# A graph layer's mixing steps with the projection placed behind the attention products

### What is the reference?

```python
msgs = edge_val[:, None] * X[edge_col]                    # aggregation
h = segment_sum(msgs, edge_row, N_NODES); gnn = h @ W.T + b

q, k, v = split(x @ Wqkv.T);  q, k = elu(q) + 1, elu(k) + 1      # mixing, 8 heads
kv, ksum = sum over nodes of k * v, and of k
z  = 1 / (q . ksum + 1e-6)
x1 = layer_norm(q kv z + x, ln1_g, ln1_b)
h  = gelu(x1 @ W1.T + b1)
mix = layer_norm(h @ W2.T + b2 + x1, ln2_g, ln2_b)

x = x + gnn + mix
x = x + ffn(layernorm(x))                                 # top 2 of 8 experts
```

### Which lines change?

In the second loop `b_project(i - 1)` stands behind pair p + 4 (so behind five pairs and `b_attend(i + 1)`), in place of behind two pairs. In the last step, which is written out, `b_project(PAIRS - 1)` stands behind four pairs in place of two, and `b_project(PAIRS)` one pair later. The programs of the other engines are unchanged.

```diff
             def b_step(i, following):
                 p = b_at(i)
-                pairs(p, p + 2)
-                b_project(i - 1, (0, 1))
-                pairs(p + 2, p + 4)
+                pairs(p, p + 4)
                 b_attend(i + 1, following)
                 pairs(p + 4, p + 5)
+                b_project(i - 1, (0, 1))
                 b_transpose(i, (0, 1))
                 pairs(p + 5, p + B_PAIRS)
                 b_hidden(i, (0, 1))
...
             b_step(PAIRS - 1, (0,))
             p = b_at(PAIRS)
-            pairs(p, p + 2)
+            pairs(p, p + 4)
             b_project(PAIRS - 1, (0, 1))
-            pairs(p + 2, p + 5)
+            pairs(p + 4, p + 5)
             b_transpose(PAIRS, (0,))
             pairs(p + 5, p + 6)
             b_hidden(PAIRS, (0,))
-            pairs(p + 6, p + 8)
+            pairs(p + 6, p + 9)
             b_project(PAIRS, (0,))
-            pairs(p + 8, COLS // 2)
+            pairs(p + 9, COLS // 2)
```

### What did one profiled run look like?

The page is one execution under the profiler, slowest core; times in us unless marked ns, Lnnn a source line. Parts: engine busy times, 40 slices in busy tenths (PEclk is TensorE's granted clock), DMA queues, the critical chain, the costliest instruction groups (busy, mean ns, idle before and its releaser), DMA issues.

```text
span 945.4 us, 14104 instructions
## 1 busy us (share of the span) xinstructions
PE 783.1 (83%) x4346; PEld 636.9 (67%) x4346; DVE 688.2 (73%) x1991; ACT 394.5 (42%) x952; POOL 603.5 (64%) x668
## 2 busy tenths in 40 slices
PE   4898679869779687878888788878888687999997
PEld 4687567657667465656655566667666536999996
DVE  8796688898897455555555588989888576766686
ACT  1674725636636032323222334233342236666551
POOL 3783687777777477777777777777777400333452
PEclk9998798898899899999998899999999788999999
DMA  8120232222224334343434343434343801000000
GB/s 245 57 84 1 68 89 81 77 78 79 80 78 80 83 101 123 100 125 100 126 102 124 106 122 110 127 104 129 104 127 103 75 0 56 13 23 24 23 29 32
DMA packets 40147, 80.04 MB, mean 85 GB/s; under 512 B 10195, under 2 KB 22920, under 8 KB 40072
## 3 DMA queue, kind: packets, MB, share of 16 engines
q0 software_dynamic: 22272, 60.85, 24.4%
q1 hardware_dynamic: 17800, 18.29, 6.2%
HBM read 72.63 MB, written 6.48 MB: 84 GB/s over the span
## 4 chain that ended last, share of the span: by engine, by line
PE 25%; DVE 16%; POOL 16%; issue 10%; ACT 2%; DVEq 1%; DMA 0%; POOLq 0%; ACTq 0%
POOL ARENA L673 15%; PE bank L1943 14%; DVE X L1237 6%; PE bank L1738 4%; DVE ARENA L1225 2%; PE bank L1912 1%; PE bank L1590 1%; PE bank L1849 1%; DVE TX L1330 1%; PE bank L1706 1%; DVE TX L1335 1%; DVE ST L1336 1%; ACT XS L865 1%; PE bank L1860 1%; DVE ST L1350 1%
## 5 line engine op out<-in xcount | busy, mean ns | idle before, releaser
L673 POOL DMA_INDIRECT ARENA<-xg_rows,ARENA x464 | 449.6, 969 | 152.0 <-issue 134.2
L1738 PE MATMUL bank<-ARENA 128*128 128x256 f32 x928 | 255.3, 415 | 82.5 <-DVE X L1237 48.4
L1237 DVE TENSOR_TENSOR X<-bank,X 128x256 f32 x464 | 194.9, 420 | 167.0 <-PE bank L1738 139.9
L1738 PEld LDWEIGHTS bank<-ARENA 128*128 128x128 f32 x928 | 179.7, 204 | 135.6 <-issue 54.0
L1225 DVE TENSOR_SCALAR ARENA<-iota,ARENA 128x128 f32<-128x128 f32 x464 | 166.5, 364 | 0.1
L1706 PE MATMUL bank<-OIA,ASA 128*128 128x128 f32 x728 | 100.3, 303 | 13.0 <-DVE ASA L1163 6.1
L1706 PEld LDWEIGHTS bank<-OIA,ASA 128*128 128x128 f32 x728 | 98.1, 219 | 19.2 <-issue 7.9
L787 ACT ACTIVATE LD<-iota,LANE 128x128 f32<-128x128 f32 x260 | 78.1, 389 | 3.6 <-PE bank L1706 3.3
L959 ACT ACTIVATE HF<-bank,FB 128x262 f32<-128x262 f32 (+1 forms) x96 | 47.0, 490 | 43.5 <-PE bank L1943 22.1
L661 POOL TENSOR_TENSOR ASA<-LHA,EPC 128x832 f32<-128x832 f32 x28 | 44.5, 1589 | 21.9 <-DVE LHA L1148 21.6
L700 POOL TENSOR_TENSOR XN<-XN,B2C 128x256 f32<-128x256 f32 x25 | 18.9, 754 | 60.9 <-DVE B2C L1520 60.9
(11 more groups left out here) (293 smaller groups left out, 1475.2 us busy)
## 6 DMA issues: line engine op xcount, KB each, us to landing
ARENA<-xg_rows,ARENA POOLq DMA_INDIRECT x464, 2.8
FW1A<-in_exp_w SPq DMA_DIRECT2D x8, 512.0 KB, 3.9
xg_rows<-XGS SPq DMA_DIRECT2D x12, 256.0 KB, 2.1
out<-YO SPq DMA_DIRECT2D x24, 128.0 KB, 1.7
X<-in_x SPq DMA_DIRECT2D x1, 1664.0 KB, 12.3
X<-in_x SPq DMA_DIRECT2D x1, 1536.0 KB, 7.9
FW<-in_exp_w SPq DMA_DIRECT2D x2, 512.0 KB, 4.4
QKVW<-in_qkv_wT SPq DMA_DIRECT2D x1, 768.0 KB
```

The source lines that it names most:

```text
L673: pool.indirect_dma_start(RING[:, at, :], None, xg_dram, bass.IndirectOffsetOnAxis(ap=SIX[:, c:c + 1], axis=0)).then_inc(gathered[at // HA ...
L1237: V.tensor_tensor(xt, pair_bank(pair)[:, half * C:(half + 1) * C], xt, ALU.add).then_inc(x_added, 1)
L1738: ins = T.matmul(pair_bank(pair)[:, u * C:(u + 1) * C], SEL[:, t % 2 * HAND + k, :], RING[:, h * HAND + k, :], start=True, stop=True)
```

### What were the times without the change?

| what | before |
|---|---|
| median of 3 runs | 942.71 us (942.09 to 945.6) |
| the profiled execution's own time | 947.15 us |
| its span | 945.4 us |
| mean granted TensorE clock | 0.937 |
| TensorE matmul busy | 783.1 us (83%) |
| VectorE busy | 688.2 us (73%) |
| GpSimd busy | 603.5 us (64%) |
| ScalarE busy | 394.5 us (42%) |
| GpSimd's gathers (L673) | 464, busy 449.6 us, mean 969 ns, idle before them 152.0 us |
| TensorE's pairs (L1738) | 928 matmuls, busy 255.3 us |

### What did the forecast say?

TensorE and VectorE were taken to pace each other, with VectorE carrying the step. Eleven steps cost 27 us, about 7 us come back (+20 us), the clock adds 10 us: 972 us, range 956 to 990.

### Faster or slower?

The edit cost 2.4% of the run time.

| what | before | after |
|---|---|---|
| median, 10 runs each | 944.15 us | 966.75 us |
| ratio of after to before | | 1.0243, 95% interval 1.0216 to 1.027 |
| profiled execution: its own time, its span | 947.15, 945.4 us | 964.72, 963.0 us |
| mean granted TensorE clock | 0.937 | 0.934 |
| TensorE matmul busy | 783.1 us | 790.2 us |

The kernel became 2.4% slower, 22.6 us. The loop lost 31.6 us (217.6 less 186.0), the part behind it won 8.7 us back, together 22.9 us; the two profiled spans differ by less, 17.6 us, because the after run reached the loop 5.2 us earlier, in stages that the change does not touch.

The account below looks back on a forecast made before the run.

Parts of the forecast that it names:

- The path: Loop step: attention, one pair and projection in a row delay the transposes from 618.1 to 620.6, 2.5 us passed to VectorE.
- Position: Loop: the projection's later place delays VectorE by 2.5 us in each of eleven steps, 27 us slower.
- Clock: Loop: TensorE idling 2.5 to 3 us per step lowers its clock; 0 to 19 us, about half taken: +10 us.
- Given back: End of the stage: with more lead for GpSimd, about 7 us of TensorE's waits for gathers vanish.
- The other side: Stage end: VectorE fills the delay, GpSimd's 1.25 us gathers set the end, time stays 942.7 us; within 0.5%, chance 0.10.

### Why was the prediction right, with one term too large?

The prediction was 972 us (956 to 990) and slower; measured were 966.75 us, against 944.15 before. Its path and its two kinds of loss are what the runs show. The nearness of the number is in part luck: one term was 9 us too large, another 4 us too small. The main cause: in each step the projection (4.2 us of TensorE) was put between VectorE's variance and the pair of gathered columns that VectorE adds up next. VectorE, which carries the loop, so waited 4.0 to 4.5 us for that pair in five of the eleven steps (7.0 us in the worst), in place of about 0.5 us in most steps before. Its waits for pairs grew from 15.4 to 43.5 us over the loop. Of a wait of 4.46 us, 1.7 us came from TensorE's clock, which also fell. With the projection moved to just ahead of the attention products, and nothing else, the kernel took 946.01 us against 946.04 before the change.

- **The path, right.** It was said that attention products, a pair and projection would stand in a row behind the variance and delay the transposes by 2.5 us, and that VectorE would wait that much longer. At full clock the transposes came 6.1 us behind the products, against 3.5 to 3.9 us in most steps before. In a kernel as after the change, but with products of zeros that fill TensorE's idle time ahead of the attention products, the clock stayed up in such a step, and VectorE's wait for the pair behind the transposes was 2.77 us, 2.3 us more than the 0.51 us before.
- **Position, 27 us for eleven steps of 2.5 us: too large.** With the clock mostly kept up by those filler products the loop was 17.8 us longer than before the change. The step that failed is "Eleven steps: 27 us". It took the 2.5 us in full eleven times. But some steps already have other waits there: where VectorE stops 1.1 or 1.8 us for the loading of its column addresses between the variance and that pair, its wait after the change can be short (0.89 us at 567.61, 1.53 us at 646.16). And the loop before the change was itself not free of losses, for it had one stretch of fallen clock (635 us) and a wait of 1.34 us for gathers (708.97).
- **Clock, 10 us, for a fall in half of the steps: right in kind, a little small.** The half was a guess. TensorE's idle piece ahead of the products was 2.3 to 2.4 us in ten of eleven steps, a little under the 2.5 to 3 us forecast, and the stretch from the products to the transposes was over 7.7 us in eight of eleven. Filling the idle piece took 13.8 us off the loop. By the medians, each against the kernel before beside it, it took the loss from 22.6 to 8.7 us.
- **Given back, 7 us: right.** The part behind the loop took 30.7 us in place of 39.4 us, 8.7 us less, as TensorE no longer waited for gathers there (6.4 us before, none after), and its clock fell less (granted 0.94 in place of 0.83). The prediction counted two waits behind the one of 3.87 us at 742.35; the profile shows one, 2.18 us at 752.21. With the last step alone changed the kernel took 945.58 us, so this does not come from the new order there.
- **The other side, that GpSimd's gathers set the end as before.** GpSimd waited 23.2 us for TensorE after the change and 1.8 us before, so it did not hold at this size. It holds for a smaller one: with only half of the projection late, 946.94 us against 946.04, and TensorE waiting for gathers again (16.2 us). The losses follow the time for which GpSimd stood: beyond the 1.8 us before it was 21.4 us after the change, with a loss of 22.6, and 7.1 us with the fillers, with a loss of 8.7; in the kernels that lost nothing that can be measured it was at most 1.6 us.

The sum that the runs give for the stage is 17.8 us of position, 13.8 us of clock, less 8.7 us given back: 22.9 us, and the medians differ by 22.6 us. The prediction's was 27, 10 and 7: 30 us. The split is that of one profiled run each, and the 17.8 us still hold the fallen clock of the first step.

### What carries over to other kernels?

When an instruction block is to fill an idle place on an in-order engine, look at which wait it fills: filling the time in which another engine computes (here ahead of the attention products) cost nothing (946.01 us against 946.04), while a block as long as 4.2 us put into a wait of 1.8 us, on the way back to the engine that carries the loop, lengthens every step. Here a second limit lay close by: GpSimd's gathers, 14 a step at 1.25 us, take 17.5 us, against steps of 16.9 us that live on gathers made earlier. As long as a delay does not stop the gathers, their end hides it; where it fills their ring and stops them, it is paid. So half of a change may cost nothing where the whole costs 2.4%. Where the move also opens an idle piece on TensorE, count the clock on top.

### What did the runs show of the hardware?

After the change TensorE stood idle for 2.3 to 2.4 us ahead of the attention products in ten of the eleven steps. In seven of the ten, matmuls behind this idle piece ran at half speed; in three the granted clock stayed at 1.00. The idle pieces do not tell the two apart: one of 1.13 us and one of 2.36 us stood ahead of the products at 675.61, with a granted clock of 1.00 behind them, and 1.14 us and 2.36 us ahead of those at 737.93, with 0.78. In the eleventh step the idle piece was 1.68 us, and the clock was low all the same (0.76).

In the profiled run of the changed kernel about 1.7 us were lost in most of the steps with the low clock (7.8 us for work of 6.1 us), and over 4 us once, at a granted clock of 0.57. Products of zeros ahead of the attention products, 1.7 us of work that nobody needs, took the loss against the kernel before from 22.6 to 8.7 us.

Work alone did not bring the clock back at once: with the whole projection ahead of the products, TensorE was once busy for the whole of 9.0 us (686 to 695 us) at a granted clock of 0.50.
